# Column sums of the unpacked nibbles, placed one token tile later in TensorE's order

### What does this kernel compute?

```python
def reference(L0_attn_data, L0_attn_weight, L0_attn_mask,
              L0_ffn_weight_packed, L0_ffn_scale, L0_ffn_zero_point, L0_ffn_bias):
    # block_mask: a 32x32 block of the weight lives where its mask sums to more than 0
    x = data                                      # (2, 4096, 4096)
    x = layernorm(x + einsum('bsk,nk->bsn', x, weight * elem_mask))
    w = (unpack_nibbles(weight_packed) - zero_point) * scale     # (4096, 4096)
    x = layernorm(x + einsum('bsi,oi->bso', x, w) + bias)
    return x
```

### What was edited?

The column sums of block ob + 1 stand behind tile 3 of block ob rather than tile 2, for blocks 0 to 5. Those of block 7 stand behind tile 0 of block 7 rather than tile 0 of block 6; in TensorE's order these two tiles follow one another. What the sums wait for is as before.

```diff
@@ -634,9 +634,9 @@
                 if ob == 0 and tt == 0:
                     column_sums(0)
-                if ob < 6 and tt == 2:
+                if ob < 6 and tt == 3:
                     column_sums(ob + 1)
-                if ob == 6 and tt == 0:
+                if ob == 7 and tt == 0:
                     column_sums(7)
```

### Where does the old version spend its time?

The page is one execution under the profiler, slowest core; times in us unless marked ns, Lnnn a source line. Parts: engine busy times, 40 slices in busy tenths (PEclk is TensorE's granted clock), DMA queues, the critical chain, the costliest instruction groups (busy, mean ns, idle before and its releaser), DMA issues.

```text
span 1104.2 us, 11872 instructions; the slowest of 8 cores (1098.2 to 1104.2 us)
## 1 busy us (share of the span) xinstructions
PE 940.1 (85%) x4639; PEld 439.1 (40%) x4688; DVE 653.0 (59%) x715; ACT 45.3 (4%) x65; POOL 10.5 (1%) x20
## 2 busy tenths in 40 slices
PE   0037387999999999999994998989989898989994
PEld 0013133444444444444452553444434343434442
DVE  3444027777777777775625456574655556575554
ACT  0000000000000000000001000000000000001111
POOL 2000000000000000000000000000000000000000
PEclk9999697999999999999997999999999999999997
DMA  9999909999999999999332402104041302303335
GB/s 241 277 278 277 257 4 304 286 308 302 299 307 307 296 302 306 291 308 213 84 44 24 39 24 24 21 29 39 29 39 29 37 7 35 28 29 124 138 138 210
DMA packets 29766, 174.93 MB, mean 158 GB/s; under 512 B 2960, under 2 KB 3088, under 8 KB 10256
## 3 DMA queue, kind: packets, MB, share of 16 engines
q1 hardware_dynamic: 24192, 157.30, 43.4%
q0 software_dynamic: 5376, 16.78, 13.5%
q10 hardware_dynamic: 144, 0.10, 0.1%
HBM read 190.94 MB, written 16.78 MB: 188 GB/s over the span
## 4 chain that ended last, share of the span: by engine, by line
PE 76%; DVE 10%; DMA 7%; issue 3%; another core or an unknown queue 2%; ACT 2%; DVEq 0%; SPq 0%; ACTq 0%; POOLq 0%
PE ps L591 36%; PE ps L619 32%; PE ps L574 4%; DMA mring<-maskn 3%; DMA wring<-wt 2%; DVE mring L334 2%; DMA mring<-pk 2%; ACT mring L494 1%; PE ps L624 1%; DVE crbf L268 1%; PE ps L630 1%; DVE xa L400 1%; DVE wbf L396 1%; DVE wbf L386 1%
## 5 line engine op out<-in xcount | busy, mean ns | idle before, releaser
L591 PE MATMUL ps<-xa,wbf 128*128 128x512 bf16 x1756 | 389.1, 381 | 1.9
L591 PEld LDWEIGHTS ps<-xa,wbf 128*128 128x128 bf16 x1792 | 174.7, 98 | 208.9 <-issue 3.8
L619 PE MATMUL ps<-mring,h 128*128 128x512 fp8e3 x768 | 190.8, 383 | 0.0
L619 PE MATMUL ps<-wring,h 128*128 128x512 fp8e3 x768 | 174.6, 382 | 0.0
L268 DVE TENSOR_REDUCE crbf<-mring 128x64 bf16<-128x2048 int32 x64 | 143.9, 2281 | 42.2 <-DMA mring<-maskn 42.1
L293 DVE TENSOR_TENSOR wbf<-wring,em 128x2048 bf16<-128x2048 f32 x62 | 139.3, 2285 | 20.6 <-DMA wring<-wt 11.4
L305 DVE TENSOR_TENSOR h<-ps,xa 128x512 bf16<-128x512 f32 x64 | 43.7, 690 | 152.9 <-PE ps L591 115.9
L386 DVE SCALAR_TENSOR_TENSOR wbf<-ps,wring 128x512 f32<-128x512 f32 x64 | 44.2, 690 | 147.4 <-PE ps L619 126.7
L619 PE MATMUL ps<-wbf,h 128*128 128x512 fp8e3 x512 | 116.4, 383 | 0.0
L619 PEld LDWEIGHTS ps<-wring,h 128*128 128x128 bf16 x768 | 75.2, 99 | 91.0 <-issue 4.1
L619 PEld LDWEIGHTS ps<-mring,h 128*128 128x128 bf16 x768 | 74.9, 99 | 85.7 <-issue 2.8
(11 more groups left out here) (55 smaller groups left out, 261.8 us busy)
## 6 DMA issues: line engine op xcount, KB each, us to landing
mring<-maskn SPq DMA_DIRECT2D x64, 1024.0 KB, 11.0
wring<-wt SPq DMA_DIRECT2D x64, 1024.0 KB, 12.0
out<-wbf SPq DMA_DIRECT2D x16, 1024.0 KB, 5.3
xa<-xT POOLq DMA_DIRECT2D x8, 1024.0 KB, 85.3
mring<-pk POOLq DMA_DIRECT2D x8, 1024.0 KB, 15.6
wring<-scr SPq DMA_DIRECT2D x8, 256.0 KB, 3.2
wring<-bir SPq DMA_DIRECT2D x8, 256.0 KB, 3.6
wbf<-zpr SPq DMA_DIRECT2D x8, 256.0 KB, 4.1
```

The source lines that it names most:

```text
L591: mm = e.matmul(ps[k % 6][:, :], wcols(v, c), xa[:, SC * c + HW * hf: SC * c + HW * (hf + 1)], start=(ci == 0), stop=(ci == C - 1))
L619: mm = e.matmul(ps[n % 3][:, :], hw, qf[ob % 3][:, qo: qo + HW], start=(c == 0), stop=(c == C - 1))
```

### How fast was the old version?

| | before |
|---|---|
| time, median of 3 runs | 1105.08 us (1104.82 to 1105.32) |
| the profiled execution's own time | 1105.96 us |
| its span, slowest core (all cores) | 1104.2 us (1098.2 to 1104.2) |
| TensorE matmul busy | 940.1 us (85%) |
| VectorE busy | 653.0 us (59%) |
| ScalarE busy | 45.3 us (4%) |
| TensorE's share of the chain that ended last | 76% |
| mean granted TensorE clock, slowest core | 0.961 |

### What happened to the run time?

New time over old: 0.965, so faster.

The kernel takes 1066.34 us (1065.19 to 1067.2) against 1104.95 us: a ratio of 0.965, 95% interval 0.9633 to 0.9667. That is 38.6 us less, where 39.0 us were forecast.

What follows compares the result with a forecast made beforehand. In the second stage TensorE was taken to set the pace, with VectorE following. Gains of 8.8 (block 0), 23.7 (six waits) and 6.5 us (lower clock) sum to 39.0 us, giving 1066 us, range 1061 to 1074.

Steps and rivals of the forecast that it cites:

- The six stops of about 4 us: Column sums of blocks 2 to 7: one more tile of 7.13 us covers each wait, all 23.7 us gained.
- the slow clock behind them: Behind six stops: 1.2 us per block beyond the wait read as lower clock; six times about 1.1 us add 6.5 us.
- a gain of 8.8 us: Block 0: tile 3, needing tile 1's epilogue (L396), starts 8.8 us earlier than the column sums did; part of 16.0 us stays.
- The strongest way to the other side: Wait moves to tile 4 and block 7's late correction adds about 7 us: 1112 us; chance of slower 0.02.
- the late correction of block 7: Block 7, one tile later: expected to have VectorE's slack; in the opposing case it adds about 7 us.

### Why was the prediction right?

**The main cause.** The time falls by 38.6 us because TensorE no longer stands still in front of the column sums. TensorE works through its program in order. Before, it reached the sums of the next block about 4 us before the end of ScalarE's cast, and in block 0 16.0 us before it; now it has one more tile, of 7.13 us, to do first. Its waits for the cast fell from 39.7 us in seven stops to none, and one new wait of 7.9 us came. That is 31.8 us less idle time on the slowest core; most of the rest is time that TensorE no longer spends at its lower clock behind the stops. The Trainium skill, page "Perfetto Trace Analysis", section "Optimization Strategy", advises to find the gaps on the engine in question, the semaphore behind each, and then to let that dependency start sooner or end faster. Here the gaps and their semaphore were found in that way, 39.7 us for the cast, but the cast starts no sooner (in block 0, 32.7 us behind the block's first sums, and 32.2 us before): the waiter was moved back in its queue.

**The six stops of about 4 us.** The prediction took all 23.7 us of them as gained and 6.5 us for the slow clock behind them, 30.2 us together. With the move in blocks 1 to 5 alone the kernel gained 25.7 us, with that of block 7 alone 5.0 us: 30.7 us. A block took 61.66 to 63.51 us from sums to sums, and takes 57.90 us now, which is nothing but eight tiles and the sums. The split between wait and clock was read a little wrong: in that trace the first of the four sums matmuls is not recorded (24 of 32 are), and its 0.2 to 0.4 us were counted as wait. On the six cores with all records the stops last 3.5 to 4.0 us, five of the six at most 3.6 us. The sum of the two terms does not change by it.

**The slow clock as a term of its own.** The prediction read the 1.2 us per block that no wait explained as a lower clock. This was only inferred then and is shown now: with 17 matmuls whose result nobody reads in each of the six stops the kernel became 0.73% faster, 8.1 us (6.2 to 9.9), and the granted clock behind them stayed at 1.00, where stretches of 8 us had shown 0.79 to 0.83 behind five of the six stops. Matmuls in the slow spells follow at 0.43 us in place of 0.22 us: of the two levels 1.2 and 2.4 GHz, the lower. A delay of the restart itself is ruled out as the cause: a block with a filled stop took 61.65 us, just as long as the one block of the kernel before whose stop left the clock at 1.00 (61.66 us). The Trainium skill, page "TensorE: Matmul & The Clock Gate", section "What's actually happening", says that TensorE's clock is set by how busy the engine has lately been, and is halved when it has been idle. The traces agree: 0.79 to 0.83 behind five stops, and 1.00 behind every stop that was filled.

**Block 0, where part of the stop stays.** The prediction gave block 0 a gain of 8.8 us: part of its stop stays, because tile 3 needs the epilogue of tile 1, which VectorE does only behind the unpacking, and that waits for the load. The mechanism is what the trace after shows: a new wait of 7.9 us for that epilogue (L396), and tile 3 starting 0.25 us after it ends. With block 0's move alone the gain was 7.0 us (4.9 to 9.2), which leaves room for 8.8 us. From the start of the first sums to the end of tile 2 of block 1 the slowest core took 103.9 us before (680.36 - 4.3 of wait - 572.20) and 96.5 us after (675.10 - 7.13 of tile 3 - 571.47), 7.4 us less. But the cores differ: the stop in block 0 took 11.7 to 16.1 us before, what stays of it takes 3.8 to 7.9 us after, and in the kernel before this load of nibbles took 13.3 us on one core and 17.3 us on another. As a mean of the eight cores the same stretch took 102.5 us before and 94.0 us after, 8.5 us less; with block 0's move alone 93.2 us, and 101.9 to 102.2 us in the three kernels that left block 0 as it was. So the term holds as a mean, and the slowest core, which sets the time, gained somewhat less. Whether putting tile 1's epilogue ahead of the unpacking would remove the remaining 7.9 us was not tried.

**The close match.** That the forecast met the measured gain to within 0.4 us (39.0 and 38.6 us) is partly luck. Each of the three parts, measured alone, is known only to about 2 us either way, and the cores differ by more than that in block 0 alone.

**The doubts that did not come true.** The strongest way to the other side was that the wait merely moves on to tile 4, and that the late correction of block 7 holds up the last pairs. In the second stage of the kernel after, TensorE has no wait other than that in block 0. The correction of block 7 waits 3.0 us for its sums, and TensorE does not wait for VectorE behind it. The loads of nibbles start a tile later, and VectorE waits for one only in block 0, as before (10.8 us against 10.3).

### What carries over to other kernels?

An engine that works in order pays for each instruction that stands too early in its program. Where a short consumer waits for a chain on other engines, compare the wait (here 4 us) with the next independent piece of work (here 7.13 us): if that piece is longer and nothing needs the consumer's result at once, put the piece first. On TensorE add to each stop what the lower clock costs behind it (here 1.0 to 1.7 us for a wait of about 4 us, from the run with the filled stops), and look for the next semaphore that will bind once the first is covered (here 7.9 us of 16.0 stayed).

### What did the runs show of the hardware that was not expected?

The clock's answer to equal stops is not uniform. On the slowest core of the kernel before, one of six stops of 3.8 to 4.3 us (at 743 us) left a granted clock of 1.00 over the next 8 us. Behind two (at 805 and 931 us) the sums still ran at the full clock, three of them recorded in 0.81 us, and the clock fell in the tile that followed; behind the other three the sums themselves took 1.48 to 1.49 us. On another core (core 7), after four stops recorded as equal, 3.60 us each, the four sums took 1.02, 1.02, 1.87 and 1.02 us.

The cost of the slow spell does not scale with the wait either. In block 0 the spell lasted about 4.9 us behind a wait of 16.0 us (kernel before), about 6 us behind one of 7.9 us (kernel after), and about 3.7 us behind one of 6.8 us (only block 0's sums moved).
